# Gate products on four column groups, stage 0's scans moved into the gates' part, W_out of a third tile in the last head stage, expert rows scattered by rank and token

## The chip, the cores and the metric

The kernel runs on one core of one Trainium2 chip. The metric is the device time of one execution in microseconds (us), everything in float32. TensorE multiplies (PE in the profile, PEld its weight loads), VectorE is DVE, ScalarE is ACT, GpSimd is POOL, and SyncE (SP) issues most DMAs. A DMA with row numbers taken from a tile (gather or scatter, `DMA_INDIRECT`) is issued by POOL.

## What is computed

One layer on a sequence of T = 2048 tokens of width 512: a gated delta rule with 16 heads, a residual and a layer norm, a mixture of experts with 2 of 8 experts per token, and again a residual and a layer norm.

```python
mixed = silu(causal_conv4(x @ W_qkv)); q, k, v = split(mixed)       # q, k l2-normed per head
beta = sigmoid(x @ W_b)                                             # [T, 16]
g = -exp(A_log) * softplus(x @ W_a + dt_bias)                       # [T, 16]
for t in range(T):                                                  # per head, S is 128x128
    S = S * exp(g[t]); S += outer(k[t], (v[t] - k[t] @ S) * beta[t]); o[t] = q[t] @ S
o = rms_norm(o * silu(x @ W_z)) * norm_weight
x1 = layer_norm(x + o @ W_out)
w = softmax over the 2 best of 8 of (x1 @ w_router)                 # expert weights of a token
y = sum_e w[e] * (silu(x1 @ gate[e]) * (x1 @ up[e])) @ down[e]      # width 192 inside
out = layer_norm(x1 + y)
```

## The kernel before

The program is a row of blocks; each gives every engine its own list of instructions, ordered by hand with semaphores, and a block begins on all engines together. T is cut into 16 tiles of 128 tokens, four of which are a block of 512 (`BT`).

**Gates part** (`build_gates`, L267). SP loads the first block of x, the weights and seven constants, then the other blocks of x. TensorE makes the projections of head stage 0, 16 tiles of 128x512, of which each is four products (`proj`, L210; one float32 product is two instructions). After the first four it makes the gate products (L335): for each of 16 token tiles four products with 128 columns of x stationary and the 32 columns of W_b and W_a (`wba`) moving. ScalarE makes beta with Sigmoid (L365) and, with VectorE, softplus; `gg` is ready (L422) before TensorE turns it (L343) and sums it with three matrices (L345 to L347). The turned `gg` goes to DRAM, and SP loads stage 0's gates from there as `gb` (L317).

**Heads part** (`build_heads`). Sixteen stages (four groups of four heads, four blocks of tokens). Each does its chunk work, and beside it TensorE makes the next stage's projections (`f` steps), ScalarE and VectorE their copies, convolution taps (L253) and silu. The order of the steps is the string `ORDER`; stage 0 is preceded by `FIRST`: for each of its four chunks a `SC` step, on VectorE four scans of `gb` (L824), and a `SEG` step, on ScalarE the exp of the result (L748). The scans need the constant `apart`, which SP loads as the last of five at the start of this part. `KT` transposes q and k of a chunk on TensorE (L593), ScalarE squares them (L755), VectorE forms `kd` (L837); the next chunk's KT waits for `kd`. The last stage has no projections to make; in their place it has `OP` steps (L580), the products with W_out of the first two of the 16 output tiles, 16 heads of two instructions each.

**MoE part** (`build_moe`). SP loads two tiles of x, zeros for `tok_d` and nine constants; TensorE and VectorE wait for the constants. Then, per token tile: `op`, the products with W_out (L1106), `ln1` on VectorE with a power on POOL (L1257), the store of the normed tile into `x1_d` (L1071), the transposes and router products (L1116, L1124), the choice of two experts (`router`), the counts (L1131) and `slot`, the place of each token in its expert's list. POOL scatters the token's number to that place in `tok_d` (L1268), one DMA per rank. `table` then gives each of the `NET` = 39 expert tiles of 128 places its row in `tok_d` and its expert. In the expert loop SP loads an expert tile's token numbers (`idx`, three ahead, L1082), POOL gathers their rows (L1277, three ahead), TensorE transposes them (L1160), makes gate and up (L1170), transposes the hidden tile (L1181) and makes down (L1190). VectorE copies the result out (L1441) and SP stores it, in the order of the places, into `yg_d` (L1090). At the end POOL gathers for each token tile the rows of rank 0 and of rank 1 from `yg_d` (L1289); VectorE adds them, weighted (L1452, L1456), and norms (statistics L1304, the norm itself L1315); SP stores `out` (L1094).

## Time and profile before

| | us |
|---|---|
| median of 3 runs | 2274.47 (2268.66 to 2277.72) |
| the profiled execution | 2272.6 |
| its span, first to last instruction | 2270.8 |
| TensorE busy (share of the span) | 2113.9 (93%) |
| VectorE busy | 1390.6 (61%) |
| ScalarE busy | 1107.0 (49%) |
| POOL busy | 523.0 (23%) |
| mean granted TensorE clock | 0.964 of full speed |

The gates part lasts until 92.5, the heads part until 1741.9, the token tiles of the MoE part until about 1984, the expert loop until 2203, and the rest is the end. Times in the rows are us from the start of the span. A row of the timeline gives the start, the duration, engine, line and operation, what is written and read, how many instructions are merged, and in square brackets how long the engine was idle before and what released it. A matmul's duration holds the pipeline's tail, so the time from one start to the next says more than the duration.

### The profile page before, as it was taken

Reading aid. Unit: us, or ns where it says so; the run is one execution under the profiler, and the core shown is the slowest. Engines: PE = TensorE matmul, PEld = TensorE weight load, DVE = VectorE, ACT = ScalarE, POOL = GpSimd, SP = SyncE. Lnnn points to the kernel's source line nnn. Section 1 sums busy time; section 2 is a strip of 40 time slices with the busy share of each in tenths; the row PEclk is TensorE's granted clock in tenths of the full one; section 3 lists DMA queues with packets and bytes.
Section 4 is the critical chain, followed back from the end, with each engine's and each line's share of the span. In section 5 each row is a group of like instructions: output and inputs, shape, how many; then the busy total and the mean of one; then the engine's idle time right before and its main releaser. Section 6 shows DMA issues by size and latency. Waiting matters only on the chain. (4 is left out here: it accounts for less than half of the span.)

```text
span 2270.8 us, 47080 instructions
## 1 busy us (share of the span) xinstructions
PE 2113.9 (93%) x17478; PEld 1309.5 (58%) x17478; DVE 1390.6 (61%) x3487; ACT 1107.0 (49%) x3660; POOL 523.0 (23%) x546
## 2 busy tenths in 40 slices
PE   8899999999999999999999999999987999779970
PEld 5456566665657566665657566665655555445540
DVE  1577777767677776867677777867653333412227
ACT  3557565565747565665747575665632000022210
POOL 0004121221304031221304131221213111211126
PEclk8999999999999999999999999999988999889995
DMA  3201021302101130202122010202122984023336
GB/s 156 62 11 57 11 79 44 83 12 56 52 16 57 48 98 12 59 14 56 45 60 94 11 59 10 61 16 56 53 90 102 176 175 111 19 72 110 103 102 199
DMA packets 130274, 153.65 MB, mean 68 GB/s; under 512 B 83504, under 2 KB 89264, under 8 KB 123136
## 3 DMA queue, kind: packets, MB, share of 16 engines
q1 hardware_dynamic: 123344, 132.00, 21.3%
q0 software_dynamic: 6704, 18.64, 2.9%
q8 instruction: 142, 2.33, 0.4%
q14 instruction: 84, 0.69, 0.1%
HBM read 110.86 MB, written 39.80 MB: 66 GB/s over the span
## 5 line engine op out<-in xcount | busy, mean ns | idle before, releaser
L219 PE MATMUL bank<-xb,W 128*128 128x512 f32 x1536 | 737.7, 605 | 8.3 <-DMA W<-in_w_qkvz 8.3
L253 DVE SCALAR_TENSOR_TENSOR acc<-raw,cw,acc 128x512 f32<-128x512 f32 x576 | 449.8, 783 | 68.3 <-ACT acc L242 59.1
L219 PEld LDWEIGHTS bank<-xb,W 128*128 128x128 f32 x1536 | 270.8, 191 | 226.8 <-issue 210.2
L222 PE MATMUL bank<-W,xb 128*128 128x512 f32 x512 | 242.5, 603 | 0.0
L961 POOL TENSOR_TENSOR o<-o,oin 128x512 f32<-128x512 f32 x32 | 44.2, 1383 | 508.1 <-DVE o L928 508.1
L961 POOL TENSOR_TENSOR o<-o,zs 128x512 f32<-128x512 f32 x32 | 43.7, 1365 | 487.4 <-DVE o L928 487.4
L222 PEld LDWEIGHTS bank<-W,xb 128*128 128x128 f32 x512 | 93.3, 192 | 96.3 <-issue 94.3
L239 ACT COPY hist<-bank 128x3 f32<-128x3 f32 x192 | 31.4, 163 | 240.2 <-PE bank L219 238.1
L242 ACT ACTIVATE acc<-bank,cw 128x512 f32<-128x512 f32 x192 | 135.4, 705 | 0.0
L1106 PE MATMUL bank<-W,xb 128*128 128x512 f32 x288 | 127.2, 595 | 0.0
L616 PE MATMUL bank<-qk 128*128 128x256 f32 x512 | 123.7, 385 | 0.9 <-DVE UP L851 0.9
L1170 PE MATMUL bank<-wgu,xb 128*128 x312 | 116.2, 496 | 1.5 <-ACT xb L1230 1.5
L851 DVE SCALAR_TENSOR_TENSOR UP<-bank,ak,UP 128x256 f32<-128x256 f32 x256 | 106.0, 476 | 13.7 <-PE bank L616 13.7
L241 ACT COPY raw<-bank 128x512 f32<-128x512 f32 x192 | 113.7, 592 | 0.0
L616 PEld LDWEIGHTS bank<-qk 128*128 128x128 f32 x512 | 96.7, 194 | 26.2 <-issue 13.9
L777 ACT ACTIVATE qse<-bank,gates 128x128 f32<-128x128 f32 x256 | 72.7, 367 | 79.6 <-PE bank L692 79.6
L824 DVE TENSOR_TENSOR_SCAN gb<-gb,apart 128x128 f32<-128x128 f32 x256 | 98.1, 450 | 3.1 <-DMA apart<-in_m_after 3.0
L915 DVE SCALAR_TENSOR_TENSOR r<-bank,gates,vh 128x128 f32<-128x128 f32 x256 | 72.1, 345 | 42.4 <-PE bank L688 42.4
L949 POOL TENSOR_TENSOR pw<-n2e,powe 128x4 f32<-128x4 f32 x64 | 64.4, 1007 | 139.9 <-DVE n2e L829 138.5
L784 ACT COPY y<-bank 128x512 f32<-128x512 f32 x64 | 37.5, 586 | 116.7 <-PE bank L699 116.7
L873 DVE TENSOR_TENSOR tmp<-Zb,Ub 128x1 f32<-128x1 f32 (+14 forms) x240 | 72.3, 301 | 36.1 <-DMA Ub<-ub_d 21.2
L1106 PEld LDWEIGHTS bank<-W,xb 128*128 128x128 f32 x288 | 53.5, 190 | 60.7 <-issue 60.7
(199 smaller groups left out, 3941.3 us busy)
## 6 DMA issues: line engine op xcount, KB each, us to landing
xb<-in_xT SPq DMA_DIRECT2D x16, 1024.0 KB, 6.0
W<-in_w_qkvz SPq DMA_DIRECT2D x16, 1024.0 KB, 5.2
gb<-g_d SPq DMA_DIRECT2D x16, 1024.0 KB, 8.5
oT_d<-oT SPq DMA_DIRECT2D x64, 256.0 KB, 2.4
xb<-oT_d SPq DMA_DIRECT2D x11, 1024.0 KB, 8.2
yg_d<-xb SPq DMA_DIRECT2D x39, 256.0 KB, 2.5
wgu<-in_w_gu SPq DMA_DIRECT2D x8, 768.0 KB, 14.4
oin<-oT_d SPq DMA_DIRECT2D x5, 1024.0 KB, 9.8
```

The costliest lines, as they stand in the source:

```text
L219: mm = self.nc.tensor.matmul(b[:, :], self.W[:, u // HG, k, (u % HG) * P:(u % HG + 1) * P], x[:, k, :], start=k == 0, stop=k == KD - 1)
L222: mm = self.nc.tensor.matmul(b[:, :], x[:, k, u * P:(u + 1) * P], self.W[:, 3, k, :], start=k == 0, stop=k == KD - 1)
L241: self.nc.scalar.copy(rw[:, TAPS - 1:], b[:, :])
L242: self.nc.scalar.activation(ac[:, :], b[:, :], ACT.Copy, scale=self.cw[:, n // NB, u * TAPS + 3:u * TAPS + 4]).then_inc(self.a_p, 1)
L253: self.nc.vector.scalar_tensor_tensor(ac[:, :], rw[:, tap:tap + BT], self.cw[:, n // NB, u * TAPS + tap:u * TAPS + tap + 1], ac[:, :], ALU ...
L616: mm = nc.tensor.matmul(bank[4 + hp][:, (h % 2) * 2 * P:(h % 2 + 1) * 2 * P], kq[:, h, 0, tok], kq[:, h, :, tok], start=True, stop=True)
L777: ins = nc.scalar.activation(qse[:, h, :], bank[3][:, h * P:(h + 1) * P], ACT.Copy, scale=gates[:, s, Q_EG, c * HG + h:c * HG + h + 1])
L824: ins = nc.vector.tensor_tensor_scan(line, line, apart[:, :], BEFORE, ALU.add, ALU.mult)
L851: ins = nc.vector.scalar_tensor_tensor(UP[:, c, h, :, :], bank[4 + hp][:, (h % 2) * 2 * P:(h % 2 + 1) * 2 * P].rearrange("p (u i) -> p u i ...
L961: nc.gpsimd.tensor_tensor(of, of, zs[s % 2][:, c, :], ALU.mult).then_inc(p_u, 1)
L1106: mm = nc.tensor.matmul(bO[i % 3][:, :], oin[i % 3][:, h, :], wo[:, h, :], start=h == 0, stop=h == H - 1)
L1170: mm = nc.tensor.matmul(bGU[s % 2][:, 0:2 * FF], xgT[s % 2][:, k, :], wgu[:, bass.ds(e, 1), k, :].rearrange("p a n -> p (a n)"), start=k = ...
```

## The change

Five edits. (1) The gate products take `wba` as the stationary operand and 512 columns of x as the moving one; the four blocks of x write to the four 32-partition groups of one bank, ScalarE copies the result to SBUF, and TensorE transposes it back in four pieces behind tile 4. (2) `apart` is loaded with the gates' constants, and the 16 scans of stage 0 stand at the end of VectorE's list in the gates part. (3) The last head stage makes a third output tile behind all its other steps; SP loads the inputs of tiles 3 and 4 at the end of the heads part; the first two token tiles of the MoE part are interleaved with tiles 3 and 4; `op` uses four banks. (4) A token's number is scattered as rank * T + token, padding places hold numbers from 2T on, `x1_d` holds the normed rows twice and a row of zeros, and a new VectorE step (`source`) caps the numbers for the gather. POOL scatters each expert tile's result to the row of `y_d` that its number names, in place of SP's store; indices come six tiles ahead and gathers four. (5) At the end SP loads plain rows from `y_d`, and ScalarE does the norm (scale and bias) in place of VectorE, which makes only the bias (`shift`). The four ops that made the places for the last gather (`slotc`) are gone.

```diff
-FIRST = "SC.0 SEG.0 SC.1 SEG.1 SC.2 SEG.2 SC.3 SEG.3"
+FIRST = "SEG.0 SEG.1 SEG.2 SEG.3"
...
-    out = [("OP", t, h) for t in range(2) for h in range(H)]
-    early, middle, late = out[:H], out[H:H + H // 2], out[H + H // 2:]
+    out = [("OP", t, h) for t in range(3) for h in range(H)]
+    early, middle, late, last = out[:H], out[H:H + H // 2], out[H + H // 2:2 * H], out[2 * H:]
...
-    return rest + middle + late + [("G", NC - 1), ("OT", NC - 1)]
+    return rest + middle + late + [("G", NC - 1), ("OT", NC - 1)] + last
...
+    def sum_gates(self, c):
+        for h in range(HG):
+            line = self.gb[:, c, h * P:(h + 1) * P]
+            ins = self.nc.vector.tensor_tensor_scan(line, line, self.apart[:, :], BEFORE, ALU.add, ALU.mult)
+        ins.then_inc(self.v_seg, 1)
...
             tiles(0, 4)
-            pe.wait_ge(s_const, 7 * 16)
-            for n in range(NTT):
-                b, c = divmod(n, NC)
-                if c == 0:
-                    pe.wait_ge(s_x[b], 16)
-                for k in range(KD):
-                    last = nc.tensor.matmul(ab[:, n, :], xs[b][:, k, c * P:(c + 1) * P],
-                                            wba[:, k, :], start=k == 0, stop=k == KD - 1)
-            last.then_inc(s_ab, 1)
-            tiles(4, 9)
+            pe.wait_ge(s_const, 8 * 16)
+            for b in range(2):
+                pe.wait_ge(s_x[b], 16)
+            pe.wait_ge(s_x[2], (NB - 2) * 16)
+            for k in range(KD):
+                for b in range(NB):
+                    last = nc.tensor.matmul(bank[4][b * 2 * H:(b + 1) * 2 * H, :], wba[:, k, :], xs[b][:, k, :],
+                                            start=k == 0, stop=k == KD - 1)
+            last.then_inc(s_pe, 1)
+            tiles(4, 5)
+            pe.wait_ge(s_cp, 1)
+            for c in range(NC):
+                last = nc.tensor.transpose(bank[3][:, c * P:(c + 1) * P], abT[:, c * P:(c + 1) * P], ident[:, :])
+            last.then_inc(s_pe, 1)
+            tiles(5, 9)
...
+            act.wait_ge(s_pe, 1)
+            nc.scalar.copy(abT[:, :], bank[4][:, :]).then_inc(s_cp, 1)
+            tiles(4, 5)
+            act.wait_ge(s_pe, 2)
+            nc.scalar.activation(by_block(beta), ab[:, :, :, 0:H], ACT.Sigmoid).then_inc(s_cp, 1)
...
             dve.wait_ge(s_tail, 1)
+            dve.wait_ge(s_const, 8 * 16)
+            dve.wait_ge(pj.d_gb, 16)
+            for c in range(NC):
+                pj.sum_gates(c)
...
-            for j in range(2):
-                sp.wait_ge(d_st[j], NS * NC // 2 * 16)
+            for t in (3, 4):
+                sp.wait_ge(e_op, t - 1)
+                load_o(t)
...
+            sp.wait_ge(q_init, 2)
+            sp.dma_start(x1_d[2 * T:, :], zero[0:1, :]).then_inc(m_x1, 16)
...
-                sp.dma_start(x1_d[i * P:(i + 1) * P, :], x1[:, i, :]).then_inc(m_x1, 16)
+                for first in (0, T):
+                    sp.dma_start(x1_d[first + i * P:first + (i + 1) * P, :], x1[:, i, :]).then_inc(m_x1, 16)
...
-                if s >= 3:
-                    sp.wait_ge(m_xg[s % 3], s // 3 * 16)
-                sp.dma_start(idx[s % 3][:, :], tok_d[bass.ds(row_of(s), P), :]).then_inc(m_idx[s % 3], 16)
...
-                sp.wait_ge(w_y, s + 1)
-                sp.dma_start(yg_d[s * P:(s + 1) * P, :], ysb[s % 2]).then_inc(m_y[s % 2], 16)
+                if s >= NIDX:
+                    sp.wait_ge(m_y[(s - NIDX) % NY], ((s - NIDX) // NY + 1) * 16)
+                sp.dma_start(idx[s % NIDX][:, :], tok_d[bass.ds(row_of(s), P), :]).then_inc(m_idx[s % NIDX], 16)
...
+            for u in range(NY):
+                sp.wait_ge(m_y[u], (NET - u + NY - 1) // NY * 16)
+
+            def load_y(i):
+                if i >= NY:
+                    sp.wait_ge(w_s2, 2 * (i - NY) + 2)
+                for r, y in enumerate((ya, yb)):
+                    sp.dma_start(y[i % NY], y_d[r * T + i * P:r * T + (i + 1) * P, :]).then_inc(m_yab[i % NY], 16)
...
-            pe.wait_ge(m_c, 9 * 16)
-            op(2, range(0, 6))
-            x_transposed(0)
-            op(2, range(6, 8))
-            scores(0)
...
+            for i in (0, 2):
+                op(3 + i // 2, range(0, 4))
+                if i:
+                    counts(i - 1)
+                else:
+                    pe.wait_ge(m_c, 10 * 16)
+                x_transposed(i)
+                op(3 + i // 2, range(4, 6))
+                scores(i)
+                op(3 + i // 2, range(6, 12))
+                counts(i)
+                x_transposed(i + 1)
+                op(3 + i // 2, range(12, 14))
+                scores(i + 1)
+                op(3 + i // 2, range(14, H))
+            for i in range(4, NTT):
...
+            for i in range(NTT):
+                act.wait_ge(w_nb, i + 1)
...
+                nc.scalar.activation(fin[i % NY], s2[i % NY], ACT.Identity, bias=nb[i % NY][:, 0:1],
+                                     scale=rstd[i % NY][:, 0:1]).then_inc(c_fin, 1)
...
+            def gather(s):
+                pool.wait_ge(w_src, s + 1)
+                if s >= NXG:
+                    pool.wait_ge(e_x, s - NXG + 1)
+                nc.gpsimd.indirect_dma_start(out=xg[s % NXG], out_offset=None, in_=x1_d,
+                                             in_offset=rows_of(src[s % NXG])).then_inc(m_xg[s % NXG], 16)
+
+            for s in range(NXG):
+                gather(s)
             for s in range(NET):
...
+                pool.wait_ge(w_y, s + 1)
+                nc.gpsimd.indirect_dma_start(out=y_d, out_offset=rows_of(idx[s % NIDX]), in_=ysb[s % NY],
+                                             in_offset=None).then_inc(m_y[s % NY], 16)
+                if s + NXG < NET:
+                    gather(s + NXG)
...
+            def source(s):
+                dve.wait_ge(m_idx[s % NIDX], (s // NIDX + 1) * 16)
+                if s >= NXG:
+                    dve.wait_ge(m_xg[s % NXG], s // NXG * 16)
+                nc.vector.tensor_scalar(src[s % NXG][:, :], idx[s % NIDX][:, :], float(2 * T), None,
+                                        ALU.min).then_inc(w_src, 1)
...
+            def shift(i):
+                dve.wait_ge(q_r, NTT + i + 1)
...
+                nc.vector.scalar_tensor_tensor(nb[i % NY][:, :], mv[i % NY][:, 0:1], -1.0, rstd[i % NY][:, :],
+                                               ALU.mult, ALU.mult).then_inc(w_nb, 1)
```

## Rows read from the trace of the kernel before

**Rows 1.** busy by stretch: us, PE PEld DVE ACT POOL (instructions), clock, DMA, GB/s

```profile
32.80:46.50 13.70, 13.70 (x67) 13.70 (x66) 0.00 (x0) 0.00 (x0) 0.00 (x0) 0.50 0.00 0
```

**Rows 2.** timeline, TensorE in the gates part and in the last stage

```profile
24.26 8.76 PE L335 MATMUL bank<-g_w,xb 128*128 128x32 f32 x64
...
46.49 5.50 PE L222 MATMUL bank<-W,xb 128*128 128x512 f32 x8
...
67.07 17.33 PE L219 MATMUL bank<-xb,W 128*128 128x512 f32 x40
...
1713.07 0.45 PE L628 MATMUL bank<-G,UP 32*32 32x32 f32 x32
...
1713.45 1.16 PE L688 MATMUL bank<-S,qk 128*128 128x128 f32 x8
```

**Rows 3.** timeline, from the gates part into stage 0

```profile
85.80 2.33 DVE L253 SCALAR_TENSOR_TENSOR acc<-raw,cw,acc 128x512 f32<-128x512 f32 x3 [1.11 <-ACT acc L242]
...
91.30 0.60 ACT L233 ACTIVATE oin<-bank 128x512 f32<-128x512 f32 x1 [2.32 <-PE bank L222]
...
92.50 1.28 ACT L748 ACT_TABLE_LOAD   x1 [0.60 <-PEq L48]
...
92.54 0.63 PE L593 MATMUL bank<-ident,qk 128*128 128x128 f32 x4 [1.27 <-PEq L48]
...
96.21 5.16 DVE L824 TENSOR_TENSOR_SCAN gb<-gb,apart 128x128 f32<-128x128 f32 x16 [3.05 <-DMA apart<-in_m_after]
...
101.94 0.26 ACT L755 ACTIVATE junk<-bank 128x128 f32<-128x128 f32 x1
...
104.45 1.11 PE L593 MATMUL bank<-ident,qk 128*128 128x128 f32 x4 [6.97 <-DVE kd L837]
```

**Rows 4.** timeline, from the heads to the MoE part

```profile
1737.61 0.60 PE L727 MATMUL bank<-ident,o 128*128 128x128 f32 x4
...
1741.90 0.33 SPq L1053 DMA_DIRECT2D xin<-in_x_tok  x1
...
1749.87 7.16 PE L1106 MATMUL bank<-W,oin 128*128 128x512 f32 x12 [11.66 <-DMA tokid<-in_m_tok]
...
1752.41 0.55 DVE L1315 TENSOR_SCALAR x<-s,mv,rstd 128x512 f32<-128x512 f32 x1 [0.73 <-POOL rstd L1257]
```

**Rows 5.** timeline, two tiles of the expert loop

```profile
2067.53 0.69 DVE L1441 COPY xb<-bank 128x512 f32<-128x512 f32 x1 [1.44 <-PE bank L1190]
...
2070.14 0.60 PE L1160 MATMUL bank<-ident,xb 128*128 128x128 f32 x4
...
2071.61 0.94 POOL L1277 DMA_INDIRECT xb<-x_d,idx  x1 [4.03 <-DMA idx<-tok_d]
...
2072.49 0.69 DVE L1441 COPY xb<-bank 128x512 f32<-128x512 f32 x1 [1.44 <-PE bank L1190]
```

**Rows 6.** the tile yg_d: SP's stores, duration ns min/median/max, first and last start

```profile
L1090 SPq DMA_DIRECT2D yg_d<-xb x39: 320/332/336, 2013.3 to 2202.9; - x39
```

**Rows 7.** DMA issues: count, median us from issue to landing

```profile
xb<-x_d,idx POOLq DMA_INDIRECT x39, 3.4
...
tok_d<-tokid,slots POOLq DMA_INDIRECT x32, 8.0
```

**Rows 8.** timeline, the end

```profile
2205.64 0.94 POOL L1289 DMA_INDIRECT W<-yg_d,slotc  x1 [16.28 <-DMA yg_d<-xb]
...
2206.89 0.95 POOL L1289 DMA_INDIRECT W<-yg_d,slotc  x1 [0.30 <-issue]
...
2208.94 0.75 DVE L1452 SCALAR_TENSOR_TENSOR W<-W,wsl,x 128x512 f32<-128x512 f32 x1 [6.05 <-DMA W<-yg_d,slotc]
...
2252.14 0.75 DVE L1452 SCALAR_TENSOR_TENSOR W<-W,wsl,x 128x512 f32<-128x512 f32 x1
...
2255.34 0.75 DVE L1452 SCALAR_TENSOR_TENSOR W<-W,wsl,x 128x512 f32<-128x512 f32 x1
...
2262.18 0.55 DVE L1315 TENSOR_SCALAR W<-W,mv,rstd 128x512 f32<-128x512 f32 x1 [0.51 <-POOL rstd L1257]
```

## What the change should do to the time

> **What bounds the kernel now.** I read the page first. TensorE is busy 93% of the span, so time is to be had only where TensorE idles, where it runs at the lower clock, or where its work shrinks. The 40 slices and the chain of waits name five such places, and the change touches all five: the gate products, the start of the first head stage, the step from the heads to the MoE part, the expert loop, and the end after the last expert tile, where TensorE does nothing. The other fifteen head stages keep their steps, so I leave them out of the sum. Ahead of each wait below I read the timeline of that stretch for the engine that ends it, then the rows per shape for what one instruction costs.
>
> **1. Gate products.** Before: 64 products of 128x32, two instructions each, from 24.26 to 46.49 [rows 2], 22.2 us. The engine is never idle in this stretch, and from 32.8 on its granted clock is 0.50 [rows 1], the 1.2 of its two levels 1.2 and 2.4 GHz, after 8 us of these narrow products. The next tile still pays: its 8 instructions show 5.50 where 40 later ones show 17.33, 0.433 each [rows 2], so 3.5 for 8; with the pipeline's tail left off that is 1.9 us of lower clock.
>
> After: 16 products with `wba` (32 columns) stationary and 512 columns moving, each block in its own column group: 32 instructions. One after another they cost 32 x 0.433 = 13.9 us, with four groups at once 3.5. No row shows column groups. The nearest is the 32x32 products of W0, spread over four diagonal tiles: 32 of them in 0.38 us, from 1713.07 to the next line's start at 1713.45, 11.9 ns each [rows 2], where 32 columns at 0.433 us per 512 are 27 ns. They overlap 2.3 times, which would make 6.0 us here. That ratio is of very short instructions, in which a fixed cost weighs more than in 512 columns, so I take 5.0, between 3.5 and 6.0, and keep 13.9 for the range. I expect the full clock, since 512-column streams hold it elsewhere [rows 2].
>
> The Trainium skill, TensorE: Matmul & The Clock Gate, Part 3, gives 2.38 times for three column groups of 512 columns; my estimate from that is 3.17 times for four, or 4.4 us, 0.6 less than my term. No run so far shows it.
>
> Added on TensorE: four 128x128 transposes, under 0.5 us (four such: 0.63 with the pipeline's tail [rows 3]). The ScalarE copy out of the bank (0.6, like the 128x512 activation in [rows 3]) lies beside the z tile that TensorE does meanwhile (3.5). The later chain (Sigmoid, softplus, gg) has to be ready before tile 9; by my walk it is, with some 5 us to spare, so tiles 5 to 8 cover it; without that cover it would cost what it is late. All blocks of x must now be there at the start: they were issued before the W tiles that landed by then, so I price this at 0. **Gain: 22.2 + 1.9 - 5.0 - 0.5 = 18.6 us (9.7 to 20.1).**
>
> **2. Scans of stage 0.** Before, the heads part starts at 92.5, 0.6 after ScalarE's last silu (91.30 + 0.60); VectorE waits for `apart` until 96.21, scans 5.16 us, ScalarE's squares start at 101.94 behind the fourth exp, and TensorE stands from 97.5 to 104.45 [rows 3]. After, the 16 scans follow the last taps (85.80 + 2.33 = 88.1): until 93.3. They end 1.4 us after ScalarE, so every engine starts the heads at about 93.9 + 0.1, 1.5 us late: that is their price on the path. Then a table load (1.28) and four exps of 128x512 (0.6 each, like the silu [rows 3], no longer paced by the scans) bring the squares to 97.8, and TensorE's second KT, which came 2.5 us after them, to 100.3. Its own work in front of it (92.54 to 97.5 before) lasts 4.9 us from 94.0, to 98.9. **Gain: 104.45 - 100.3 = 4.2 us.** That KT ran at the lower clock after its wait (1.11 against 0.63 [rows 3]); keeping the clock would add up to 2, losing it at the longer gap before the heads would take 2. Bounds 2 to 6. One constant fewer on SP and one more in the gates part: 0.4 us of issue each, beside waiting.
>
> **3. Third tile of W_out.** Before, TensorE ends the heads at 1738.2 and waits 11.66 us: SP starts on the constants at 1741.90, and they are in at 1749.87; its next 12 products show 7.16 us, 5.2 at the full rate, so about 2.0 of lower clock [rows 4]. After, the third tile (32 x 0.433 = 13.9 us) stands in front of the end of the heads part. The trace's other such boundary let nobody through before the last engine was done [rows 3], so SP, VectorE and POOL start the MoE part only at 1738.2 + 13.9 + 0.6 = 1752.7. SP's queue of twelve loads again takes 8.0 us: constants at 1760.7. TensorE fills only 3.5 us with four heads of tile 3 and then needs the first normed tile, 3.1 us after the constants (1749.87 to 1752.96 [rows 4]): 1763.8. It idles 0.6 + 7.6 us, and again at the lower clock for 2.0. From there both orders do the same work, so **the gain is 11.66 + 2.0 - 8.2 - 2.0 = 3.5 us.** If the boundary let SP pass while TensorE still works, all 11.7 would go; if routing then starts late, nothing is gained: bounds 0 to 11.7. The second store of each normed tile and its SP issue (0.33 each) hide in a 15 us tile period.
>
> **4. Expert loop.** A tile takes 4.96 us (y copies at 2067.53 and 2072.49 [rows 5]) on a busy TensorE. The 39 stores run from 2013.3 to 2202.9 [rows 6]: 189.6 for 38 periods, where 38 x 4.96 less the 2.7 by which the last two are shorter (no gate products follow) make 185.8. So 3.8 us were lost, to gathers that came late: POOL issued one at 2071.61 after waiting for indices [rows 5], and with a landing of 3.4 [rows 7] it comes at 2075.0, when the transpose would be due (2070.14 + 4.96 = 2075.10). After, indices are fetched six tiles ahead and gathers run four ahead, but behind a scatter on POOL. From a y copy (2072.49): copy 0.69, scatter 0.94 + 0.30, so the gather is issued about 2.0 later, and its rows are needed two periods after 2070.14, at 2080.06: it may take 5.6 us, against 3.4. I let most of the 3.8 go (0.5 left), and pay 0.3 at the start for the added VectorE step between index and gather. **Gain: 3.0 us (-3 to 3.8).** What is late next is TensorE itself.
>
> **5. End.** Before: store at 2202.9 [rows 6], first fetch issued 2205.64, first sum 2208.94; then 3.20 us per tile (2252.14, 2255.34), VectorE without a gap; the last normed tile ends at 2262.73 [rows 8]. After: the scatter replaces the store. No row has a scatter of 2 KB rows; the gather of the same rows lands in 3.4, the scatter of single words in 8.0 [rows 7], the first fetch used at 3.3 [rows 8]; I take 3.4, nearest in bytes. Then two plain loads, 3.3 like that fetch: first sum at about 2209.7. Per tile VectorE loses the 0.55 norm (now on ScalarE, 0.6, beside it) and gains a 128x1 step of about 0.1: 2.75. SP's three issues per tile (3 x 0.4) and 768 KB per 2.75 us fit beside it. 15 x 2.75 + 4.7 for the last tile (4.2 before, plus the hop to ScalarE) gives 2255.7. **Gain: 7.0 us (2 to 9: landing of 8.0, or 2.95 per tile, at one end).**
>
> **Sum.** 18.6 + 4.2 + 3.5 + 3.0 + 7.0 = 36.3. The profiled execution took 2272.6 (span 2270.8 and 1.8 around it): 2236.3. The median shown is 1.9 above that execution; between the two I say 2237.
>
> **Rivals.** *Column groups run one after another.* For it: no row shows them at once, and the four share all rows of the array. Against: the diagonal tiles overlap. Price 8.9: 2246. *The boundary lets SP pass.* Against: SP began both parts together with the last engine's end. Price -8: 2229. *The change of the expert rows doesn't deepen the prefetch:* each gather now waits in POOL's order for the y copy of four tiles earlier, so if the slack is used up the 3.8 us stay: 2240, inside my own range. *Slower: the gather lands late behind the scatter.* Place: POOL's one queue, each tile. It decides from a landing of 5.6. Were it 8.0, like the scatter of single words [rows 7], the period would be 8.0 + 2.0 - 2.6 = 7.4 us, 2.4 more on 35 tiles: 85 us, 2322. From 6.6 on, about 1.0 per tile, the whole gain is gone. Against: gathers issued back to back, 1.25 apart, served a first sum after 3.3 us [rows 8], and a row of 2 KB is no single word.
>
> The Trainium skill, DMA: Bandwidth & Descriptors, Two DMAs through the same engine are not ordered, says that one queue's descriptors start in order but are pipelined, so a later one waits for no earlier write to finish. By that the gather would keep near 3.4 to 4.7 and this rival would not come about; no row here has a scatter ahead of a gather.
>
> **Chances.** Forecast 0.68, groups one after another 0.12, boundary open 0.07, late gathers with a time above 2286 0.06, a smaller loss of 0.7 to 1.3 us per tile that eats the gain 0.04, something smaller still 0.03. The range takes in the serial groups and the open boundary's near side: 2226 to 2249. A measurement can tell about 0.5% (11 us) from no change: faster 0.90, same 0.04, slower 0.06.
>
> **What would show it.** In the profile after: the gate products in 4 to 6 us at full clock (14 would be serial); the heads starting 1.5 us later after the scans and KT.1 within 6.5 us of that start; a TensorE idle of some 7.6 us behind four heads of tile 3; tile periods of 4.96 without gaps and gathers landing under 5.6; a cadence of 2.75 at the end. I am wrong if the products are serial, if the MoE constants land before the third tile ends, or if transposes in the loop wait for gathers.

## The result and the profile after

The changed kernel takes 2238.84 us (median of 4 runs, 2234.91 to 2243.25) against 2276.09 for the kernel before on the same chip: a ratio of 0.9839, 95% interval 0.9803 to 0.9875. The forecast was 2237, the range 2226 to 2249. The profiled execution of the changed kernel is the longest of its four, 2243.25, with a span of 2241.5; the one of before had 2272.6 and 2270.8. So the two traces show 29.3 us of gain where the medians show 37.3 and the sum of the prediction was 36.3. Part of this chapter is about that difference.

Both spans cut at the same instructions (starts in TensorE's timeline: first gate product, first product of the heads, first and last instruction of OT, first of the last scores, first transpose of the first and the last expert tile). OT is the step that turns a chunk's output on TensorE (`bank<-ident,o`); the scores are a token tile's router products. "After again" is a later execution of the same changed kernel (x1 below). The forecast has the 1.5 us by which the scans delay the heads in the first line, and the same 1.5 in the second.

| stretch, us | before | after | after again | forecast gain | gain in "after" |
|---|---|---|---|---|---|
| start to gate products | 24.26 | 24.80 | 24.32 | 0 | -0.54 |
| gate products to heads | 68.28 | 49.57 | 49.57 | 18.6 - 1.5 | 18.71 |
| heads to first OT | 90.72 | 84.55 | 83.86 | 4.2 + 1.5 | 6.17 |
| first OT to last OT | 1554.68 | 1556.20 | 1550.43 | 0 | -1.52 |
| last OT to last scores | 238.32 | 243.31 | 233.86 | 3.5 | -4.99 |
| last scores to first expert tile | 22.58 | 22.55 | 21.58 | -0.3 | 0.03 |
| first to last expert tile | 193.68 | 189.16 | 188.80 | 3.3 | 4.52 |
| last expert tile to end | 78.28 | 71.35 | 70.78 | 7.0 | 6.93 |
| span | 2270.8 | 2241.5 | 2223.2 | 36.3 | 29.3 |

**The gates part and the start of the heads** in the timeline of the changed kernel (start us, duration us, engine, line, operation, tiles, shape, count, and in brackets the engine's idle time before it with its releaser):

```profile
24.80 0.62 PE L349 MATMUL bank<-xb,g_w 128*32 128x512 f32 x2
24.81 0.62 PE L349 MATMUL bank<-g_x,g_w 128*32 128x512 f32 x2
...
28.37 3.70 PE L232 MATMUL bank<-W,xb 128*128 128x512 f32 x8
31.91 0.60 PE L355 MATMUL bank<-ident,g_abT 128*128 128x128 f32 x4
...
47.59 17.33 PE L229 MATMUL bank<-xb,W 128*128 128x512 f32 x40
...
74.37 0.63 PE L622 MATMUL bank<-ident,qk 128*128 128x128 f32 x4 [2.58 <-PEq L49]
...
75.47 3.38 PE L229 MATMUL bank<-xb,W 128*128 128x512 f32 x4
...
80.84 0.60 PE L622 MATMUL bank<-ident,qk 128*128 128x128 f32 x4
```

The 32 gate products run from 24.80 to 28.37, two and two blocks 0.01 apart: 3.57 us at a granted clock of 1.00, against 22.2 [rows 2]. The tile that took 5.50 there takes 3.70. Tile 9's 17.33 us of products begin at 47.59 instead of 67.07. The heads begin 74.37, late by the scans (2.58 of idle time where 1.27 stood [rows 3]), and the second KT comes 6.47 later, without idle time before it; 11.91 in [rows 3]. The four products at 75.47 take 3.38 instead of 1.88: the lower clock after the 2.58 of idle time, the -2 of the prediction's bounds.

**From the heads to the MoE part:**

```profile
1714.79 0.60 PE L756 MATMUL bank<-ident,o 128*128 128x128 f32 x4
1715.23 13.90 PE L609 MATMUL bank<-W,oin 128*128 128x512 f32 x32
...
1729.41 0.33 SPq L1081 DMA_DIRECT2D xin<-in_x_tok  x1
1729.45 3.67 PE L1146 MATMUL bank<-W,xb 128*128 128x512 f32 x8 [0.33 <-PEq L521]
...
1739.90 1.09 PE L1156 MATMUL bank<-ident,x 128*128 128x128 f32 x4 [6.77 <-DVE x L1363]
1740.78 3.57 PE L1146 MATMUL bank<-W,xb 128*128 128x512 f32 x4
```

The boundary waits for the third tile: SP's first load stands at 1729.41, at the end of the 13.90 us. TensorE fills 3.67 us and idles 6.77 (forecast: 3.5 and 7.6), and four products then take 3.57 instead of 1.88. Up to the fifth tile's scores, where both orders are in step again, the changed kernel wins 4.0 us here. Then it loses 9.0 in one place. The chain of waits shows it (start us, length us, what), and in the timelines the two instructions behind it: VectorE's sum of the seventh tile, and TensorE's counts of the sixth, whose routing stands behind that sum in VectorE's order:

```profile
1774.71 36.56 DMA xin<-in_x_tok
...
```

```profile
1811.39 0.69 DVE L1371 TENSOR_TENSOR s<-bank,xin 128x512 f32<-128x512 f32 x1 [14.52 <-DMA xin<-in_x_tok]
...
1816.03 0.60 PE L1171 MATMUL bank<-sel,lt 128*128 128x8 f32 x2 [5.49 <-DVE sel L1395]
```

The load of the seventh tile of `x_tok`, 256 KB, issued at 1774.71, lands after 36.56 us. VectorE waits 14.52 for it, TensorE 5.49, and the lower clock behind that takes 3.5 more: the scores of the seventh tile follow those of the one before by 24.47 us, where all others of the steady part take 15.46.

**The expert loop** (two tiles; then, from the DMA issues between 2000 and 2165, the count and the median us from issue to landing) **and the end:**

```profile
2095.40 0.96 POOL L1331 DMA_INDIRECT xb<-x_d,src  x1 [0.30 <-issue]
2095.75 0.60 PE L1204 MATMUL bank<-ident,xb 128*128 128x128 f32 x4
...
2100.71 0.60 PE L1204 MATMUL bank<-ident,xb 128*128 128x128 f32 x4
```

```profile
y_d<-W,idx POOLq DMA_INDIRECT x34, 2.7
xb<-x_d,src POOLq DMA_INDIRECT x34, 3.3
```

```profile
2179.77 0.69 DVE L1488 COPY W<-bank 128x512 f32<-128x512 f32 x1 [2.05 <-PE bank L1234]
2187.03 0.75 DVE L1503 SCALAR_TENSOR_TENSOR xb<-W,wsl,x 128x512 f32<-128x512 f32 x1 [6.57 <-DMA W<-y_d]
...
2190.68 0.75 DVE L1503 SCALAR_TENSOR_TENSOR xb<-W,wsl,x 128x512 f32<-128x512 f32 x1 [0.97 <-DMA W<-y_d]
...
2198.64 0.75 DVE L1503 SCALAR_TENSOR_TENSOR xb<-W,wsl,x 128x512 f32<-128x512 f32 x1
...
2201.30 0.75 DVE L1503 SCALAR_TENSOR_TENSOR xb<-W,wsl,x 128x512 f32<-128x512 f32 x1
```

From the third tile on every period is 4.96, none longer; before, 17 of them were 5.0 to 5.8. Scatters land in 2.7, gathers in 3.3. The first sum stands 6.57 behind the end of the last y copy (6.8 forecast; 6.04 from the last store in [rows 6, 8]), the steps from tile to tile are 2.65 to 2.72, for 3.20 [rows 8]. Two are longer: 3.64 from the first tile to the second, whose loads land late, and 3.06 in the middle, so the mean is 2.78; before, it was 3.31.

### The profile page after: what moved, and what is told of

Same layout as the page of the kernel before. It is cut to its first block and busy times, and to the rows that moved or that the text cites. A ratio compares the mean times of both kernels' runs of the same rounds, so it can differ in the third digit from the quotient of the medians.

```text
span 2241.5 us, 46952 instructions
## 1 busy us (share of the span) xinstructions
PE 2097.5 (94%) x17386; PEld 1290.8 (58%) x17386; DVE 1385.5 (62%) x3525; ACT 1117.8 (50%) x3675; POOL 533.4 (24%) x554
```

## Experiments

Stretches are those of the table above, read from each run's timeline. The changed kernel on the same chip is x1 for x2 to x4 (2225.86) and x12 for x5 to x11 (2227.55); x13 ran on a third chip, and only once.

### The changed kernel again

> The changed kernel, nothing edited. In its first profile the stretch from the first to the last OT of the heads gave back 1.5 us in sum, with a jump of 6.3 us in one stage (TensorE at 0.50 from 761.4 to 775.1). Theory A: that is chance of the granted clock; in this profile the jump is in another stage or absent, while the waits that belong to the program stay: TensorE idle 6.8 us after the end of the heads and 5.5 us in the token part behind a load of x_tok that takes 36 us, tile periods of 4.96 us in the expert loop. Theory B: the change makes it, and the same stage loses 6 us again. Time 2235 to 2243 us either way.

(The two times at 0.50 in this text carry an offset of 10.5 us; on the span's clock they are 750.9 and 764.4.) Measured: 2225.86 (2223.84 to 2230.67), below the low end of what was expected and 13 us below the first median, with before at 2270.94, 5 us below its first median. Two things are gone. The first is the stage in the heads (busy time of each stretch; the third number from the right is TensorE's granted clock). In the first profile of the changed kernel:

```profile
750.90:764.40 13.50, 13.50 (x143) 8.40 (x142) 5.85 (x15) 2.78 (x9) 0.00 (x0) 0.50 0.01 2
```

and in this one, the same steps:

```profile
740.00:752.00 12.00, 8.72 (x283) 4.39 (x282) 7.58 (x21) 5.56 (x18) 0.00 (x0) 1.00 0.30 94
752.00:766.00 14.00, 13.81 (x226) 10.67 (x226) 9.17 (x21) 8.89 (x23) 4.21 (x5) 1.00 0.01 4
```

The stage took 110.9 us there and 104.9 here. In the thirteen traces of the changed kernel and its variants four have that stretch at 0.50 in that stage and nine do not, one program with and without among them: theory A, chance of the execution. In front of it TensorE stood 1.50 and 2.12 us, the second of them waiting for nothing that the profile shows. The second thing is the wait for `x_tok`: here that load lands after 28.0 us and nobody waits (x11 below). What stays is what belongs to the program: 6.79 us of idle time behind the boundary, periods of 4.96, the end.

### The third tile of W_out, three ways

Undone, behind the boundary as a whole, and split:

```diff
 # x3: as a whole behind the boundary   (x9: [:4] of it ahead, range(4, H) behind)
-    out = [("OP", t, h) for t in range(3) for h in range(H)]
+    out = [("OP", t, h) for t in range(2) for h in range(H)]
...
+            op(2, range(0, H))
             for i in (0, 2):
                 op(3 + i // 2, range(0, 4))
 # x4: also the order of the kernel before in the token part
+            pe.wait_ge(m_c, 10 * 16)
+            op(2, range(0, 6))
+            x_transposed(0)
+            op(2, range(6, 8))
...
```

> The third tile's part of the change undone: two tiles of W_out in the last stage, the third spread over the first two tiles of the token part as in the kernel before; everything else as in the changed kernel. By the prediction's term this costs 3.5 us: 2242. By the two traces the change won 4.0 us at the boundary and lost 9.0 us in the token part: undone it is 5.0 us faster, 2234, with SP's wait of 12 us and no wait for x_tok.

> The third tile of W_out is multiplied as the first work of the MoE part, behind the boundary, instead of as the last of the heads, ahead of it. Theory A (the boundary lets no engine through until the third tile ends, and the constants then take 7.2 us with nothing for TensorE to do): SP starts 13.9 us earlier, the constants are in before the tile ends, the idle 6.8 us and about 2.0 us of lower clock go: 8.8 us less than the changed kernel, 2230; the weights also have 13.9 us more, so that the wait of 5.5 us for x_tok and the lower clock behind it shrink too, to 2221 at most. Rival B (the token part is bound by its transfers, whatever the order): TensorE stands later instead, for the gain of the boundary: 0 to 2 us less, 2237 to 2239.

> The third tile of W_out is split: four of its 16 heads ahead of the boundary (3.5 us, enough to cover the 2.8 us in which TensorE stood there when the whole tile came behind), twelve behind it (10.4 us, beside the loads of the constants). Theory A (TensorE's idle time and the lower clock after it are what the boundary costs): neither idle time nor lower clock is left between the last OT and the first scores, that stretch takes 20 us instead of 28.6 to 29.1 in the changed kernel and 24.2 with the whole tile behind: 8.5 us less than the changed kernel. Rival B (the normed tiles come too late, as the constants take longer beside the loads of the attention output): TensorE waits before the first transposes instead, and the time is that of the whole tile behind, 4 us less in this stretch.

| | last OT to first scores | last OT to last scores | median |
|---|---|---|---|
| changed kernel (x1; chip of x3, x4) | 28.63 | 233.86 | 2225.86 |
| changed kernel (x12; chip of x9) | 29.19 | 236.67 | 2227.55 |
| x4, undone | 23.56 | 240.80 | 2237.00 |
| x3, behind | 24.19 | 229.43 | 2226.39 |
| x9, split | 19.97 | 224.94 | 2220.55 |

(In x4 the first scores stand ahead of half of the third tile; there only the second column compares.) Behind the boundary, TensorE in x4, then in x3, then in x9:

```profile
1726.67 8.32 PE L1146 MATMUL bank<-W,oin 128*128 128x512 f32 x12 [12.97 <-DMA tokid<-in_m_tok]
```

```profile
1720.22 15.67 PE L1146 MATMUL bank<-W,oin 128*128 128x512 f32 x32 [2.82 <-PEq L521]
```

```profile
1710.58 3.60 PE L609 MATMUL bank<-W,oin 128*128 128x512 f32 x8
1714.48 10.54 PE L1146 MATMUL bank<-W,oin 128*128 128x512 f32 x24 [0.30 <-PEq L521]
1724.86 3.60 PE L1146 MATMUL bank<-W,xb 128*128 128x512 f32 x8
1728.29 0.60 PE L1156 MATMUL bank<-ident,x 128*128 128x128 f32 x4
```

x4: undone, the stretch takes 6.9 us more; neither 3.5 more nor 5.0 less. The idle time of 12.97 is longer than before's 11.66 [rows 4], probably since the loads of two tiles of the attention output, 1 MB each, now stand ahead of the constants: 10.2 us from SP's first issue for 8.0. (Its profiled run also holds the 0.50 stage of the heads, 6 us.) The "5.0 less" rested on the 9.0 of waiting, which this chip doesn't have. x3: SP goes through 11.2 us earlier, not 13.9 (its first load stands 3.1 us behind the last OT, for 14.3), and only half of the 8.8 is won, 4.4 in either column: the boundary waits for the copy of the last OT and for SP, which issues its store and two loads until 1719.8, so TensorE idles 2.82 before the tile, and the tile takes 15.67 for 13.90 at the lower clock that follows. In the median nothing of this shows (2226.39 for 2225.86); x3's profiled run also has the 0.50 stage. x9 fills just these 2.8 us with four heads, and this stretch is as theory A has it: idle times of 0.30 and none, the granted clock 1.00 throughout, 19.97 where 20 was expected, 8.7 and 9.2 less than in the two traces of the changed kernel; its median is 7.0 below that of x12. What the prediction named as the boundary's cost (constants behind it, TensorE without work, lower clock) is what is there.

### Loads in the token part

```diff
 # x2, x10
-                if i < E_:
-                    sp.dma_start(wgu[:, i, :, :], w_gu[:, i, :, :]).then_inc(m_w, 16)
...
+                if i % 2 == 0:
+                    e = i // 2
+                    sp.dma_start(wgu[:, e, :, :], w_gu[:, e, :, :]).then_inc(m_w, 16)
...
 # x11
+                if 2 <= i < 6:
+                    for e in (2 * i - 4, 2 * i - 3):
```

> The eight experts' weights are loaded in every second tile of the token part instead of in each of the first eight; nothing else. Theory A (the loads of x_tok stand in one queue behind the weights, which come faster since the first four tiles take 8.6 us each instead of 15.5): the idle time of 5.49 us and some 3.5 us of lower clock behind it go, every tile from the fourth on takes 15.46 us, 9.0 us less than the changed kernel: about 2230 us. Theory B (the second store of each normed tile is what fills the queue): the wait stays, under 2 us less: 2237 to 2239.

> The opposite of spreading: all eight experts' weights issued two by two in the tiles 2 to 5 of the token part, nothing else changed. Theory A (the loads of x_tok stand behind the weights in one queue, with some 31 us until a late one holds up TensorE): some 2.3 MB more stand ahead of the loads of tiles 5 to 7, 13 us at the 180 GB/s of this stretch, so that such a load lands after about 40 us and TensorE idles some 9 us in the token part on any chip, with lower clock behind it: 9 to 15 us more than the changed kernel. Theory B (the wait of the first profile came from something else than the queue): no wait, no change.

> The changed kernel for a third time, as the measure of the two others on the same chip. 2224 to 2231 if no load of x_tok holds up TensorE (landing under 31 us), 2233 to 2243 if one does; the split and spread version is 8 us or more below it.

The load of the seventh tile of `x_tok` in four runs, from the DMA issues of those moments (KB each, us to landing): the changed kernel again (x1), a third time (x12), spread (x2), and dense (x11).

```profile
xin<-in_x_tok SPq DMA_DIRECT2D x1, 256.0 KB, 28.0
```

```profile
xin<-in_x_tok SPq DMA_DIRECT2D x1, 256.0 KB, 33.1
```

```profile
xin<-in_x_tok SPq DMA_DIRECT2D x1, 256.0 KB, 22.3
```

```profile
xin<-in_x_tok SPq DMA_DIRECT2D x1, 256.0 KB, 34.7
```

TensorE's counts of the sixth tile in x12 and in x11, and SP's last weight load before it loads the seventh tile in x11:

```profile
1803.79 0.39 PE L1171 MATMUL bank<-sel,lt 128*128 128x8 f32 x2 [1.98 <-DVE sel L1395]
```

```profile
1811.64 0.60 PE L1172 MATMUL bank<-sel,lt 128*128 128x8 f32 x2 [9.05 <-DVE sel L1396]
```

```profile
1766.60 5.57 SPq L1098 DMA_DIRECT2D wd<-in_w_dn  x1
```

x2 by itself told nothing: x1 had no wait to lose on that chip, and 2227.24 against 2225.86 is no difference. But it shortened the landing from 28.0 to 22.3. The series shows more. In the changed kernel the load lands after 28.0 (nobody waits), 33.1 (TensorE idles 1.98) and 36.6 (5.49): taken from either of the two waits, 33.1 - 1.98 and 36.6 - 5.49, up to 31.1 us are free. x11 puts the weights closer together and nothing else: TensorE idles 9.05 (9 expected), and the median is 14.6 above the changed kernel's (9 to 15 expected), 2242.15 against 2227.55. The load lands after 34.7, not the 40 that were expected; the rest of the wait is that SP needs 5.57 us for the issue of the weight load in front of it (0.71 in x12), and so issues this load 18.6 us after that of the sixth tile, for 13.0: 5.5 late and 34.7 - 31.1 = 3.6 over make 9.1. So the wait is that of a load in a queue behind the weights. Against theory B of x2, the second store of the normed tiles, speaks x4: it has that store and the slower first tiles of the kernel before, and its slowest load of `x_tok` lands after 24.4, where the kernel before, without the store, has 24.9. The store wasn't taken away by itself.

Seven traces have this token part unaltered: the three of the changed kernel, x5 to x7 and x13. In five of them the load lands after 25.5 to 28.3 and nobody waits. In the 28 us behind its issue the DMA engines are as busy in the slow execution as in the others, but move less (share of their time and GB/s, the two numbers at the end; first trace, x12, x1):

```profile
1774.71:1802.71 28.00, 28.00 (x86) 13.86 (x84) 8.99 (x52) 1.77 (x4) 5.12 (x6) 1.00 0.92 152
```

```profile
1765.90:1793.90 28.00, 28.00 (x85) 13.79 (x84) 9.05 (x52) 1.77 (x4) 5.12 (x6) 1.00 0.95 184
```

```profile
1767.20:1795.20 28.00, 28.00 (x84) 13.80 (x83) 9.08 (x52) 1.77 (x4) 5.12 (x6) 1.00 0.95 199
```

Why they move less in one execution than in another, no run here tells.

### The gate products in one column group after the other

```diff
-            for k in range(KD):
-                for b in range(NB):
+            for b in range(NB):
+                for k in range(KD):
```

> The two loops of the gate products changed over: the eight products of one block follow each other, so that consecutive instructions go to one column group; same 32 instructions, same result. Theory A (column groups work at once only when consecutive instructions go to different ones): about 32 x 0.433 = 13.9 us instead of the 3.6 us measured, a little less where one block's last meets the next one's first: 10.3 us more than the changed kernel, all of it on the path. Theory B (what made the products short is the 512-column form alone): 3.6 us again, no change.

The timeline of TensorE:

```profile
24.31 4.08 PE L349 MATMUL bank<-xb,g_w 128*32 128x512 f32 x13
27.80 0.62 PE L349 MATMUL bank<-g_x,g_w 128*32 128x512 f32 x1
28.23 0.59 PE L349 MATMUL bank<-xb,g_w 128*32 128x512 f32 x1
...
33.10 3.70 PE L232 MATMUL bank<-W,xb 128*128 128x512 f32 x8
```

8.79 us: 5.2 more than 3.57, half of the 10.3 expected. Neither theory is right as it stood. Taken apart, the first block's eight instructions start 0.43 apart from 24.31, and the second block's first starts with the fifth of the first, at 26.05; the first of the third (`g_x`) at 27.80, ahead of the second block's last three (`xb`, 28.23 on). So two blocks at a time run side by side for half of their length. That groups work at once holds; that it needs interleaved instructions holds by half. On the span the 5.2 us all count: gate products to heads 54.79 for 49.57. The median is 2235.17, 7.6 above the changed kernel's on that chip; this profile also has the 0.50 stage.

### Stage 0's scans

```diff
 # x6
-FIRST = "SEG.0 SEG.1 SEG.2 SEG.3"
+FIRST = "SC.0 SEG.0 SC.1 SEG.1 SC.2 SEG.2 SC.3 SEG.3"
...
-            for c in range(NC):
-                pj.sum_gates(c)
 # x13: also apart among the constants of the heads again
```

> Stage 0's scans put back into the heads part, everything else as in the changed kernel. Theory A (the prediction's term, with 4.8 us read from the two traces of before and after): KT.1 of the first stage again stands behind the fourth scan, with about 7 us of idle TensorE in front of it; 4 to 5 us more than the changed kernel at the first OT. Theory B (all of the 24.3 us by which the first OT came earlier belong to the gate products): no change.

> Stage 0's scans back in the heads part and their constant `apart` loaded there again too, as in the kernel before; gate products, third tile and expert rows as in the changed kernel. With the scans alone put back, the first OT came 2.6 us later than in the changed kernel. Theory A (the rest of the 4.8 us between the traces of before and after is the load of `apart`, which the scans waited for until 3.7 us after the start of the heads): the first OT comes about 4.8 us later than in the changed kernel, near 162.5, and TensorE idles about 7 us before the second KT. Theory B (the scans alone are all of this term, the rest is the gate products): 2.6 us later again, near 160.3.

The second KT in x6, and VectorE's scans and the second KT in x13:

```profile
81.42 1.11 PE L619 MATMUL bank<-ident,qk 128*128 128x128 f32 x4 [3.78 <-DVE kd L858]
```

```profile
76.95 5.15 DVE L217 TENSOR_TENSOR_SCAN gb<-gb,apart 128x128 f32<-128x128 f32 x16 [3.20 <-DMA apart<-in_m_after]
...
85.18 1.11 PE L618 MATMUL bank<-ident,qk 128*128 128x128 f32 x4 [7.12 <-DVE kd L858]
```

From the first gate product to the first OT: x1 133.43 and x12, on x6's chip, 133.72; x6 135.92, x13 140.07. The scans cost 2.2 to 2.5 us in the heads part, less than theory A of x6 said, the load of their constant 4.1 more, 6.4 to 6.6 in all. (Whole times tell nothing here: x6 has a median of 2234.54, with runs from 2228.14 to 2242.67, x13 its one 2232.05.) x13's 164.93 for the first OT is past theory A's 162.5; its second KT takes 1.11 for 0.60, as lower clock follows the idle time of 7.12. So of this term the smaller part is the work that was moved, the larger one a load that had been issued in a part where the engine could only wait for it. x13 against before also prices the gate products alone: gate products to heads is 48.26 in x6 and x13, 68.28 before, so 20.0 us.

### Three gathers ahead instead of four

```diff
-NIDX, NXG, NY = 6, 4, 4
+NIDX, NXG, NY = 6, 3, 4
```

> Gathers run three tiles ahead instead of four, everything else as in the changed kernel. Theory A (the prediction's slack of 5.6 us, one tile period less): a gather has 0.6 us from its issue to its use and lands after 3.4, so each tile waits; the period becomes 2.0 + 2.35 + 3.4 = 7.75 us instead of 4.96, 2.8 us more on about 35 tiles: near 2325 to 2340. Theory B (a gather's real slack is larger, the fourth buffer isn't what took the gaps of the loop away): period 4.96, no change.

Two tiles in its timeline, TensorE's transposes and POOL's gather between them:

```profile
2049.31 0.66 PE L1204 MATMUL bank<-ident,xb 128*128 128x128 f32 x4 [1.79 <-DMA xb<-x_d,src]
...
2053.98 0.96 POOL L1331 DMA_INDIRECT xb<-x_d,src  x1 [0.30 <-issue]
...
2057.35 0.66 PE L1204 MATMUL bank<-ident,xb 128*128 128x128 f32 x4 [2.86 <-DMA xb<-x_d,src]
```

2367.66 us, a ratio of 1.0428 (1.0383 to 1.0474): theory A, and dearer than it said. This period is 8.04: copy 2.41 behind the transposes (2051.72), gather 2.26 behind the copy, use 3.37 behind the gather. The sum was 2.35 + 2.0 + 3.4. The mean over 38 tiles is 8.56, because the waits bring the lower clock into the tiles. One buffer less costs 140 us on that chip; the fourth is what the loop's gain stands on.

### The version with both

x9's split with x2's spread weights.

> The third tile of W_out split four heads ahead of the boundary and twelve behind, and the experts' weights loaded in every second tile. From the runs so far: the split takes 8.7 us out of the stretch from the last OT to the first scores; the spread weights bring the longest landing of a load of x_tok from 28 us to 22, which pays only in executions in which the changed kernel waits for it (9.0 us there). So 8 to 9 us less than the changed kernel on the same chip where that does not wait, up to 18 where it does. Rival: the earlier start of the token part lets the loads collide elsewhere, and less than 5 us are left.

2218.33 us (2216.39 to 2227.56), against 2227.55 (2226.37 to 2238.24) for the changed kernel on the same chip: 9.2 less. Against before 0.9768 (0.9745 to 0.9792). The load of `x_tok` lands after

```profile
xin<-in_x_tok SPq DMA_DIRECT2D x1, 256.0 KB, 22.2
```

so that 8.9 of the 31.1 us are left that the changed kernel has. Its median is below those of both kernels. x9's split alone has 2220.55 on that chip; between 2218.33 and that no difference is shown, so the gain is the split's.

## Why the prediction was right, step by step

**Gate products: right, a little low.** 20.0 us for 18.6, at the end of the range (20.1). The term took 5.0 us for the products "between 3.5 and 6.0"; they take 3.57, so four groups run 13.9 / 3.57 = 3.9 times as fast as one after another. The ratio of 2.3 of the very short instructions was the wrong row to lean on, for the reason the text itself gave. The prediction's estimate from the 2.38 times for three column groups in the Trainium skill, TensorE: Matmul & The Clock Gate, Part 3, was 4.4 us, nearer but above the measured time too. The cover before tile 9 held: no idle time stands ahead of the gate sums. One reading was off without touching the sum: the narrow products of the kernel before were at 0.50 from 29.7 on, 5.4 us after they began, not 8.

**Scans: right.** 18.71 + 6.17 in the two lines together, less 20.0 for the gate products, leave 4.9 for 4.2 in the first pair of traces; taken back with the load, 6.4 to 6.6. The delay of the heads was 1.3 (1.5), the second KT 6.47 behind the start (6.5 at most). The prediction's row had the load (VectorE "waits for `apart` until 96.21") and counted the time, but wrote the gain under the scans; x6 and x13 show which of the two carries it.

**Third tile: the mechanism right, the term wrong in sign in the first trace.** The boundary waits, the constants take 7.2 for 8.0, the idle time is 6.77 for 7.6: 4.0 us won up to the fifth tile's scores. The step that failed is "From there both orders do the same work", on which the gain of 3.5 rests. The work is the same, but the first four tiles take 8.6 us each instead of 15.5, and SP issues a pair of weights, 1.15 MB, with each of the first eight tiles. Five pairs were issued in the 39 us up to the load of the seventh tile; it landed after 36.6 where 31.1 are free, and the term came out at -5.0. Where the load lands in time the same term is +4.5 (x1 against before), or +6.9 (x1 against x4). In the seven traces with this token part it is +3.7 to +4.5 in five, +1.6 in x12 and -5.0 in the first: the step that failed leaves the load so little to spare that the execution decides. The second store, which was to "hide in a 15 us tile period", isn't shown to cost anything (x4). The prediction followed the DMAs of the boundary and not those of the eight tiles behind it.

**Expert loop: right, 4.5 for 3.0.** All 3.8 us of late gathers went, where 0.5 was to stay, and the start of the loop, charged 0.3, won 0.8 instead (first period 6.34 for 7.13). The rival of the late gathers didn't come: behind a scatter a gather lands after 3.3, and the 8.0 of the single words is no measure for rows of 2 KB. By the Trainium skill, DMA: Bandwidth & Descriptors, Two DMAs through the same engine are not ordered, one queue's descriptors start in order but are pipelined; the trace agrees, as the gather, issued 1.3 us behind a scatter that lands after 2.7, takes no longer than 3.3. The rival's price was summed wrong: gathers four ahead have their rows due two periods on, so a landing of 8.0 makes two periods of 2.35 + 2.0 + 8.0, 6.2 us each and not 7.4, 43 us in all and not 85, and the gain is gone from a landing of some 7.7 and not 6.6. x7 shows how near the edge this stands: with one period less the loop takes 8.04.

**End: right.** 6.9 for 7.0: the first sum 0.2 earlier, 2.78 per tile on the mean for 2.75, which gives back 0.5, and the last tile 4.4 for 4.7. The short steps, 2.65 to 2.72, beat the 2.75; the wait of the second tile, for loads that the sum took to fit beside the work, takes that back.

**The sum.** In the profiled execution 29.3 instead of 36.3: third tile -8.5, gate products +1.6, scans +0.5, expert loop +1.6, start -0.5, and -1.5 in the other stages of the heads, which were left out of the sum: the one at 0.50 lost 6, others won 4.5. Of these, some 3.2 are in the third to fifth stage (each from its first OT to the next stage's), 101.4 to 101.5 us where the kernel before has 102.4 to 102.7: an idle time of TensorE of 0.89 to 1.17 in each of them, waiting for nothing that the profile shows, is gone. All thirteen traces have these stages so (one of them once at 101.8), so it is no chance of the changed kernel's executions; of the kernel before there is one trace, and what took the idle time away, no run tells. In the first median, 2238.84, most of this cancels against a kernel before that was itself at 2276.09. So 2237 is partly luck: in two later measurements the changed kernel takes 2225.86, just below the range, and 2227.55, at its low end, and the gain is 45 and 48 us. The sign, the size of four of five terms and the rivals that stayed away were foreseen; the one new wait was not.

## What to carry over

When work is moved so that some tiles pass faster, follow every queue past the point where "the same work" begins again: what was issued once per tile now comes closer together, and the load that has least time to spare waits behind it. A barrier is best met, as x9 shows, with just enough work ahead of it to cover the slowest other engine, and the rest behind it to cover the loads that it holds back. A constant wants to be loaded one part before its use; here its load was worth more than the work that was moved with it.

## What the runs showed of the hardware that was not expected

- TensorE started matrix products ahead of earlier ones in its program, where they go to another column group: in x5 the third block's first (27.80) before the second block's last three (28.23, 28.65, 29.08).
- Four column groups of 512 columns ran at once almost for free: 3.57 us for what 0.433 each, one after another, would make 13.9.
- Idle times as short as 2.58 and 2.82 us were followed by the lower of the clock's two levels (0.50 from 75.1 to 78.4 in the changed kernel, from 1721.6 to 1724.9 in x3), while 0.30 in x9 was not. It isn't certain: the same 2.58 at the start of the heads was followed by no lower clock in x5 and x7. A gap with the lower clock behind it is dearer than its length: x3's 2.82 cost 4.6, where x12's 1.98, with none, cost 2.25.
- The same load of 256 KB in the same program took 28.0, 33.1 and 36.6 us in three executions, in which the DMA engines, 0.92 to 0.95 busy, moved 199, 184 and 152 GB/s. The changed kernel, which has 31.1 us for it, had medians of 2225.86, 2227.55 and 2238.84, 13 us apart; the kernel before, measured beside it, 2270.94, 2275.57 and 2276.09, 5 apart.
- The issue of a load can itself hold SP up: in x11 weight loads took 5.57 and 7.42 us to issue, where those before them took 0.43 to 0.85.
